# A second, unused product in every pair of recurrence steps: one full-size fp32 matmul of 256 columns, overwritten by the outer products

## The chip, the cores and the metric

One Trainium2 chip, of which the kernel uses one core. The metric is the device time of one execution in microseconds. Engines: PE (TensorE, matmuls; PEld are its weight loads), DVE (VectorE), ACT (ScalarE), POOL (GpSimd), SP (SyncE, which issues DMAs).

## The reference, cut to what matters

The reference is a block of three parts on a batch of 8 sequences of 512 tokens with 128 channels: half a mixture-of-experts layer, a recurrent mixer, and half the same expert layer again. The change lies in the recurrence of the mixer:

```python
def step(s, t):
    x_t, b_t, c_t = t
    s = jnp.clip(s * A + b_t[:, None, :] * x_t[:, :, None], -10.0, 10.0)
    y = jnp.sum(c_t[:, None, :] * s, axis=-1)
    return (s, y)
_, ys = jax.lax.scan(step, s0, xs)
y = ys.transpose(1, 0, 2) * jax.nn.silu(z)
```

`s` has 8 sequences x 128 channels x 32 states, and 512 steps follow one another. `x_t` comes from a projection, a causal convolution with four taps and a SiLU; `b_t` and `c_t` are projections of it. All arithmetic is fp32.

## The kernel before

The kernel is written by hand, engine by engine: each engine has its own list of instructions, in program order, and waits on semaphores. There is no scheduler. Its stages: a normalization, routing and the experts; the entry of the mixer; `scan` (line 816), the recurrence; the end of the mixer with two normalizations; routing and the experts again; the last sum.

In `scan` a **step** is one of the 512 times, a **pair** two steps, a **quad** four (128 of them) and a **chunk** 32 steps or 8 quads (16 of them). The state lies as 128 partitions (8 sequences x 16 states) x 2 halves x 128 channels.

- **VectorE** runs the recurrence itself: for each step and half, L1083 multiplies the old state with the decay into `sc_scaled`, and L1091 adds the outer product out of a PSUM bank, clips, and writes the new state. Four such operations make a step, each waits for the one it needs.
- **TensorE** makes the outer products `b_t x_t` ahead of time, in `outer(q)` (L908): for each of the quad's two pairs and each half one product on 32 rows of the array (the rows that belong to the pair, `32 * r`) and all 128 columns, with 256 moving columns, into that pair's PSUM bank `u_bank[pair % 4]`. Before the first half the engine waits until the steps of four pairs ago have left the bank (L905). `contract(q)` (L923) is the sum over states: eight products on 128 rows x 32 columns for a quad whose steps are done.
- In between, TensorE's list carries the preparation of the next chunk: two convolution taps behind quads 0 and 1 of a chunk each (L863), two transposing products and two of `b` behind quad 3 (L871, L873), four for `c` behind quad 5 (L881); and for the chunk's output two turning products behind quad 2 (L812) and one gate projection behind quad 4 (L888). All of these use the whole array.
- **ScalarE** and **GpSimd** move and prepare what lies between; they are mostly idle.

TensorE's order within a chunk is: `outer(q + 1)`, `contract(q - 1)`, and then whatever of the preparation belongs to quad q. It is set by the loop at L931. Two `outer` groups stand ahead of it or at its beginning, before the first contraction.

An fp32 product appears as two matmul records in the profile (512 outer products, 1,024 records of L908).

Of the kernel before, what the change touches and what calls it, by code (L numbers as in the profile page):

```python
# [22 lines left out]
BATCH, L, D = 8, 512, 128  # L23
# [784 lines left out]
def turn_y(pe, T, bank):  # L808

    out = bank[:, 0:BATCH * CH].rearrange("p (b t) -> p b t", b=BATCH)  # L810
    for m in range(CH // BLK):
        last = pe.matmul(out[:, :, m * BLK:(m + 1) * BLK], T.ys[:, m, :], T.order[:], start=True, stop=True)  # L812
    return last


def scan(nc, T):
# [6 lines left out]
    with ExitStack() as ctx:  # L823
# [29 lines left out]
        u_bank, y_bank, side, decay_bank, prep = T.bank[0:4], T.bank[4], T.bank[5], T.bank[6], T.bank[7]  # L853
        decay = decay_bank[:, 0:HALVES * D].rearrange("p (h d) -> p h d", h=HALVES)

        with nc.Block() as block:
            @block.tensor
            def _(pe):
                def convolve(k, taps):
                    if taps[0] == 0 and k >= 1:  # L860
                        pe.wait_ge(c_taken, k * HALVES)
                    for tap in taps:
                        made = pe.matmul(prep[:, 0:BATCH * CH], T.conv_diag[:, tap, :], T.xa[:, :, k * CH + tap:k * CH + tap + CH],  # L863
                                         start=(tap == 0), stop=(tap == 3))
                    if taps[-1] == 3:
                        made.then_inc(conv_made, 1)

                def project_x(k):
                    pe.wait_ge(xc_made, k + 1)
                    for m in range(BLKS):  # L870
                        pe.matmul(prep[:, m * D:(m + 1) * D], xc[:, m, :, :, :].rearrange("p s a b -> p (s a b)"), T.ident[:], start=True, stop=True)  # L871
                    for m in range(BLKS):
                        last = pe.matmul(prep[:, BLKS * D + m * ST:BLKS * D + (m + 1) * ST], xc[:, m, :, :, :].rearrange("p s a b -> p (s a b)"), T.b_t[:], start=True, stop=True)  # L873
                    last.then_inc(xb_made, 1)

                def project_c(k):
                    pe.wait_ge(xd_made, k + 1)
                    pe.wait_ge(b_taken, k + 1)
                    for h in range(HALVES):
                        for m in range(BLKS):  # L880
                            last = pe.matmul(prep[:, (h * BLKS + m) * P:(h * BLKS + m + 1) * P], T.c_rep[:, h, :, :].rearrange("p b n -> p (b n)"),  # L881
                                             xc[:, m, :, :, :].rearrange("p s a b -> p a s b"), start=True, stop=True)
                    last.then_inc(c_product, 1)

                def project_z(k):
                    if k >= 1:
                        pe.wait_ge(y_copied, k)
                    pe.matmul(side[:, 0:BATCH * CH], T.in_t[:, D:2 * D], tokens[:, :, k * CH:(k + 1) * CH],  # L888
                              start=True, stop=True).then_inc(z_made, 1)

                def turn(k):
                    pe.wait_ge(z_taken, k + 1)
                    pe.wait_ge(y_taken, BLKS * (k + 1))
                    turn_y(pe, T, side).then_inc(y_turned, 1)

                def outer(q):

                    if q % (CH // Q) == 0:
                        pe.wait_ge(xd_made, q // (CH // Q) + 1)
                        pe.wait_ge(wb_made, (q // (CH // Q) + 1) * HALVES)  # L900
                    m = q // 4 % (2 * BLKS)
                    for h in range(HALVES):
                        for pair in (2 * q, 2 * q + 1):
                            if h == 0 and pair >= 4:
                                pe.wait_ge(steps, 8 * (pair - 3))  # L905
                            r, a = pair % 4, pair // 4 % 2
                            rows = slice(32 * r, 32 * r + 32)
                            last = pe.matmul(u_bank[pair % 4][:, h * 256:(h + 1) * 256], wb[rows, m, h, a, :],  # L908
                                             xd[rows, m, :, :].rearrange("p i d -> p (i d)"), start=True, stop=True)
                            if h == 1:  # L910
                                last.then_inc(u_made, 1)

                def contract(q):

                    if q % (CH // Q) == 0:
                        pe.wait_ge(cm_made, (q // (CH // Q) + 1) * BLKS * HALVES)
                    if q % 4 == 0 and q >= 4:
                        pe.wait_ge(y_taken, q // 4)
                    pe.wait_ge(steps, 16 * (q + 1))
                    for h in range(HALVES):  # L920
                        for v in range(4):
                            t = 4 * q + v
                            last = pe.matmul(y_bank[32 * v:32 * v + 32, 0:D], cm[:, t % (2 * CH), h, :], state[:, t % RING_T, h, :],  # L923
                                             start=(q % 4 == 0 and h == 0), stop=(q % 4 == 3 and h == 1))
                    last.then_inc(y_made, 1)

                convolve(0, range(4))
                project_x(0)
                project_c(0)
                outer(0)  # L930
                for q in range(QUADS):  # L931
                    k, j = divmod(q, CH // Q)
                    if q + 1 < QUADS:
                        outer(q + 1)
                    if q >= 1:
                        contract(q - 1)
                    if k + 1 < NCH:
                        if j == 0:
                            convolve(k + 1, (0, 1))
                        if j == 1:  # L940
                            convolve(k + 1, (2, 3))
                        if j == 3:
                            project_x(k + 1)
                        if j == 5:
                            project_c(k + 1)
                    if j == 2 and k >= 1:
                        turn(k - 1)
                    if j == 4:
                        project_z(k)
                contract(QUADS - 1)  # L950
# [257 lines left out]
```

## Time and profile before

| | us |
|---|---|
| median of 3 runs (902.15 to 913.31) | 906.42 |
| profiled execution | 907.64 |
| its span | 906.2 |
| PE busy | 702.1 (77%) |
| DVE busy | 660.1 (73%) |
| POOL busy | 322.6 (36%) |
| ACT busy | 209.9 (23%) |
| mean granted TensorE clock | 0.756 |

The busy times are sums over stages with different limits. The recurrence takes about half of the span, from 236.9 us, where the first outer product begins, to 679 us, where the last contraction ends. A busy TensorE may run at either of two clocks: the granted clock is given as a share of 2.4 GHz, 1.00 or 0.50 (1.2 GHz), and a window that holds both shows a value between. The time that a matmul row gives includes the tail of the pipeline; what one group costs the next is read from start to start.

### The profile page before, as it was taken

The numbers are of one execution on the slowest core, as the hardware profiler recorded it, in microseconds if no ns is written. First come the engines' busy times: TensorE is split into PE (matmuls) and PEld (weight loads), VectorE is DVE, ScalarE is ACT, GpSimd is POOL, SyncE is SP. The second block draws the span as 40 slices with busy tenths as digits, with TensorE's granted clock in tenths as the row PEclk, the third lists the DMA queues.
The fourth block names the chain that finished last, engine by engine and source line by source line (L and its number), as shares of the span: only waits on it lengthen the run. The fifth ranks groups of instructions, "written<-read, shape, count | busy, mean of one in ns | idle before, by whom it ended". The sixth has DMA issues, their size and how long they took to land. (4 is left out here: it accounts for less than half of the span.)

```text
span 906.2 us, 15758 instructions
## 1 busy us (share of the span) xinstructions
PE 702.1 (77%) x5257; PEld 517.1 (57%) x5257; DVE 660.1 (73%) x2893; ACT 209.9 (23%) x615; POOL 322.6 (36%) x382
## 2 busy tenths in 40 slices
PE   5448877607899999999999999999994544768760
PEld 4437876603566665666666666666654443767750
DVE  7663444355489999999999999999998966344434
ACT  3213333315211111111101111101103521344330
POOL 0067777520322112222112222112203506777652
PEclk9998889957658766788766787667857555999895
DMA  9501112130000000000000000000000110111116
GB/s 278 138 18 45 45 44 47 33 94 0 1 1 1 2 1 2 2 2 1 2 1 1 2 2 1 1 2 1 2 1 1 47 46 22 44 47 41 40 37 185
DMA packets 38607, 29.01 MB, mean 32 GB/s; under 512 B 4448, under 2 KB 35008, under 8 KB 38528
## 3 DMA queue, kind: packets, MB, share of 16 engines
q1 hardware_dynamic: 33056, 17.75, 7.2%
q0 software_dynamic: 4992, 10.23, 4.2%
q8 instruction: 42, 0.69, 0.3%
q14 instruction: 37, 0.30, 0.1%
q10 hardware_dynamic: 480, 0.04, 0.0%
HBM read 16.61 MB, written 11.40 MB: 31 GB/s over the span
## 5 line engine op out<-in xcount | busy, mean ns | idle before, releaser
L1091 DVE CUSTOM_DVE_ANT_0 sc_state<-sc_scaled,bank 128x128 f32<-128x128 f32 x1024 | 245.8, 281 | 32.0 <-PE bank L908 31.0
L1083 DVE TENSOR_TENSOR sc_scaled<-sc_state,bank 128x128 f32<-128x128 f32 x1024 | 243.5, 278 | 0.0
L908 PE MATMUL bank<-sc_xd,sc_wb 32*128 32x256 f32 x1024 | 222.4, 520 | 13.8 <-DVE sc_state L1091 13.1
L908 PEld LDWEIGHTS bank<-sc_xd,sc_wb 32*128 32x128 f32 x1024 | 134.1, 244 | 74.7 <-DVE sc_state L1091 52.3
L654 PE MATMUL bank<-e_weights,e_hidden 128*128 128x128 f32 x624 | 95.2, 301 | 46.3 <-ACT e_hidden L679 32.4
L679 ACT ACTIVATE e_hidden<-bank,e_weights 128x128 f32<-128x128 f32 x312 | 88.5, 371 | 143.8 <-PE bank L645 104.6
L654 PEld LDWEIGHTS bank<-e_weights,e_hidden 128*128 128x128 f32 x624 | 85.0, 211 | 52.8 <-ACT e_hidden L679 37.0
L923 PE MATMUL bank<-sc_state,sc_cm 128*32 128x128 f32 x2048 | 107.6, 343 | 1.3 <-DVE sc_state L1091 1.3
L737 POOL DMA_INDIRECT ffn_out<-e_outs,give_to x78 | 88.1, 1129 | 43.3 <-DVE e_outs L704 26.8
L1051 POOL TENSOR_TENSOR xt<-sc_yc,z 128x256 f32<-128x256 f32 x15 | 11.0, 730 | 255.4 <-ACT sc_yc L1000 255.4
L923 PEld LDWEIGHTS bank<-sc_state,sc_cm 128*32 128x32 f32 x2048 | 61.1, 132 | 63.3 <-DVE sc_scaled L1083 30.1
L732 POOL DMA_INDIRECT e_rows<-tokens,take_from x78 | 84.5, 1083 | 32.3 <-issue 21.9
L645 PE MATMUL bank<-e_xt,e_weights 128*128 128x128 f32 x624 | 93.9, 300 | 0.0
L704 DVE TENSOR_TENSOR e_outs<-bank,e_weights 128x128 f32<-128x128 f32 x78 | 22.7, 291 | 91.6 <-remote 53.4
L645 PEld LDWEIGHTS bank<-e_xt,e_weights 128*128 128x128 f32 x624 | 87.3, 216 | 0.0
L694 DVE COPY e_weights<-tables 128x1156 f32 x78 | 61.4, 787 | 32.9 <-issue 32.2
L204 PE MATMUL bank<-ident,xn 128*128 128x128 f32 x96 | 23.2, 401 | 56.6 <-DVE xn L182 50.6
L863 PE MATMUL bank<-xa,conv_diag 128*128 128x256 f32 x128 | 65.0, 664 | 1.0 <-PEq L383 1.0
L204 PEld LDWEIGHTS bank<-ident,xn 128*128 128x128 f32 x96 | 17.8, 210 | 63.6 <-DVE xn L182 44.9
L863 PEld LDWEIGHTS bank<-xa,conv_diag 128*128 128x128 f32 x128 | 37.3, 321 | 20.1 <-issue 14.3
L987 ACT ACTIVATE ys<-bank 128x128 f32<-128x128 f32 x32 | 8.9, 278 | 162.7 <-PE bank L923 162.7
L1045 POOL TENSOR_TENSOR sc_cm<-sc_cr,mask_b 128x128 f32<-128x128 f32 x64 | 27.3, 459 | 34.5 <-ACT sc_cr L979 34.4
(171 smaller groups left out, 667.0 us busy)
## 6 DMA issues: line engine op xcount, KB each, us to landing
tokens<-xn SPq DMA_DIRECT2D x8, 512.0 KB, 4.5
x<-L_attn_x SPq DMA_DIRECT2D x4, 512.0 KB, 6.2
tables<-L_ffn_W SPq DMA_DIRECT2D x1, 2048.0 KB, 9.3
tables<-L_ffn_W SPq DMA_DIRECT2D x8, 256.0 KB, 7.0
rb_got<-ffn_out SPq DMA_DIRECT2D x4, 512.0 KB, 6.7
rl_got<-ffn_out SPq DMA_DIRECT2D x4, 512.0 KB, 6.0
out<-x SPq DMA_DIRECT2D x4, 512.0 KB, 3.2
e_rows<-tokens,take_from POOLq DMA_INDIRECT x78
```

Of the source, the lines that this page charges most:

```text
L204: last = pe.transpose(banks[(2 * g + half) % len(banks)][:, n % 4 * P:(n % 4 + 1) * P], T.xn[:, self.tiles[g][n], :], T.ident[:])
L645: last = pe.matmul(up[r % 2][:, c * P:(c + 1) * P], weights[r % AHEAD][:, c * P:(c + 1) * P], xt[r % AHEAD][:], start=True, stop=True)
L654: last = pe.matmul(down[r % 2][:, 0:D], hidden[r % 2][:, c, :], weights[r % AHEAD][:, W2_AT + c * D:W2_AT + (c + 1) * D], start=(c == 0), ...
L679: made = act.activation(hidden[r % 2][:, c, :], up[r % 2][:, c * P:(c + 1) * P], ACT.Gelu, bias=weights[r % AHEAD][:, B1_AT + c:B1_AT + c ...
L694: dve.tensor_copy(weights[r % AHEAD][:], flat[:, bass.ds(e * WROW, WROW)]).then_inc(w_made, 1)
L732: pool.indirect_dma_start(rows[i % RING][:], None, tokens, bass.IndirectOffsetOnAxis(ap=T.take_from[:, i:i + 1], axis=0)).then_inc(loaded[ ...
L737: pool.indirect_dma_start(ffn_out, bass.IndirectOffsetOnAxis(ap=T.give_to[:, n:n + 1], axis=0), outs[n % RING][:], None).then_inc(stored[n ...
L863: made = pe.matmul(prep[:, 0:BATCH * CH], T.conv_diag[:, tap, :], T.xa[:, :, k * CH + tap:k * CH + tap + CH], start=(tap == 0), stop=(tap ...
L908: last = pe.matmul(u_bank[pair % 4][:, h * 256:(h + 1) * 256], wb[rows, m, h, a, :], xd[rows, m, :, :].rearrange("p i d -> p (i d)"), star ...
L923: last = pe.matmul(y_bank[32 * v:32 * v + 32, 0:D], cm[:, t % (2 * CH), h, :], state[:, t % RING_T, h, :], start=(q % 4 == 0 and h == 0), ...
L1083: dve.tensor_tensor(scaled[:, h, :], state[:, old, h, :], decay[:, h, :], ALU.mult).then_inc(steps, 1)
L1091: dve._custom_dve(ADD_CLIP, out=state[:, new, h, :], in0=scaled[:, h, :], in1=u_bank[pair % 4][:, at:at + D], s0=10.0, s1=-10.0).then_inc( ...
```

## The change

In `outer`, ahead of a pair's first outer product and behind its wait, one more product is made: the identity as the stationary operand, on all 128 rows and columns, and the 256 columns of `T.in_t` (a weight table that is never written during the recurrence) as the moving one. It goes into the first 256 columns of the pair's bank, which the outer product of the first half then overwrites. That makes 256 added products; the result is unchanged.

```diff
@@ -904,6 +904,8 @@
                             if h == 0 and pair >= 4:
                                 pe.wait_ge(steps, 8 * (pair - 3))
                             r, a = pair % 4, pair // 4 % 2
+                            if h == 0:
+                                pe.matmul(u_bank[pair % 4][:, 0:2 * D], T.ident[:], T.in_t[:], start=True, stop=True)
                             rows = slice(32 * r, 32 * r + 32)
                             last = pe.matmul(u_bank[pair % 4][:, h * 256:(h + 1) * 256], wb[rows, m, h, a, :],
                                              xd[rows, m, :, :].rearrange("p i d -> p (i d)"), start=True, stop=True)
```

Engine PE, a stretch of a chunk before the change, quads 0 and 1 with their taps: `bank<-sc_xd,sc_wb` is the outer product, `bank<-sc_state,sc_cm` the contraction, `x4` counts products.

```order
L863 MATMUL bank<-xa,conv_diag 128x256 x2
L908 MATMUL bank<-sc_xd,sc_wb 128x256 x4
L923 MATMUL bank<-sc_state,sc_cm 32x128 x8
L863 MATMUL bank<-xa,conv_diag 128x256 x2
L908 MATMUL bank<-sc_xd,sc_wb 128x256 x4
L923 MATMUL bank<-sc_state,sc_cm 32x128 x8
```

The same engine and place after it; the added product is now line 908, the outer product line 910, the contraction line 925.

```order
L863 MATMUL bank<-xa,conv_diag 128x256 x2
L908 MATMUL bank<-in_t,ident 128x256
L910 MATMUL bank<-sc_xd,sc_wb 128x256
L908 MATMUL bank<-in_t,ident 128x256
L910 MATMUL bank<-sc_xd,sc_wb 128x256 x3
L925 MATMUL bank<-sc_state,sc_cm 32x128 x8
L863 MATMUL bank<-xa,conv_diag 128x256 x2
L908 MATMUL bank<-in_t,ident 128x256
L910 MATMUL bank<-sc_xd,sc_wb 128x256
```

Four outer products stood in a row; now a product on the full array stands ahead of the first and between the first and the other three.

## Rows read from the trace of the kernel before

**Rows 1.** Page, costliest groups: busy us, mean ns of one | idle before, releaser.

```profile
L1091 DVE CUSTOM_DVE_ANT_0 sc_state<-sc_scaled,bank 128x128 f32<-128x128 f32 x1024 | 245.8, 281 | 32.0 <-PE bank L908 31.0
L1083 DVE TENSOR_TENSOR sc_scaled<-sc_state,bank 128x128 f32<-128x128 f32 x1024 | 243.5, 278 | 0.0
```

**Rows 2.** Waits, 260 to 690 us: total us, times, longest.

```profile
DVE sc_state L1091 <- PE bank L908: 20.2, 29, 1.8
```

**Rows 3.** Timeline, VectorE: start us, us, engine line op, count.

```profile
399.78 0.48 DVE L1091 CUSTOM_DVE_ANT_0 sc_state<-sc_scaled,bank 128x128 f32<-128x128 f32 x2
...
406.27 0.48 DVE L1091 CUSTOM_DVE_ANT_0 sc_state<-sc_scaled,bank 128x128 f32<-128x128 f32 x2
```

**Rows 4.** Timeline, TensorE, at full clock; idle before in brackets.

```profile
281.47 0.71 PE L812 MATMUL bank<-order,ys 128*128 128x128 f32 x4
282.11 1.13 PE L908 MATMUL bank<-sc_xd,sc_wb 32*128 32x256 f32 x8
283.17 0.65 PE L923 MATMUL bank<-sc_state,sc_cm 128*32 128x128 f32 x16
283.75 0.71 PE L871 MATMUL bank<-ident,sc_xc 128*128 128x128 f32 x4
...
284.75 1.13 PE L908 MATMUL bank<-sc_xd,sc_wb 32*128 32x256 f32 x8
...
286.39 0.70 PE L888 MATMUL bank<-xt,in_t 128*128 128x256 f32 x2
287.02 1.28 PE L908 MATMUL bank<-sc_xd,sc_wb 32*128 32x256 f32 x8
288.23 0.65 PE L923 MATMUL bank<-sc_state,sc_cm 128*32 128x128 f32 x16
288.81 1.16 PE L881 MATMUL bank<-sc_xc,c_rep 128*128 128x128 f32 x8
...
293.67 2.07 PE L908 MATMUL bank<-sc_xd,sc_wb 32*128 32x256 f32 x6 [0.85 <-DVE sc_state L1091]
```

**Rows 5.** Timeline, TensorE, at half clock.

```profile
257.59 1.22 PE L888 MATMUL bank<-xt,in_t 128*128 128x256 f32 x2
...
299.93 2.08 PE L863 MATMUL bank<-xa,conv_diag 128*128 128x256 f32 x4
301.93 2.08 PE L908 MATMUL bank<-sc_xd,sc_wb 32*128 32x256 f32 x8
303.94 1.08 PE L923 MATMUL bank<-sc_state,sc_cm 128*32 128x128 f32 x16
304.95 2.08 PE L863 MATMUL bank<-xa,conv_diag 128*128 128x256 f32 x4
```

**Rows 6.** Timeline, TensorE, the start of the recurrence.

```profile
236.93 2.04 PE L908 MATMUL bank<-sc_xd,sc_wb 32*128 32x256 f32 x16 [0.25 <-POOL sc_wb L1035]
238.90 1.14 PE L863 MATMUL bank<-xa,conv_diag 128*128 128x256 f32 x4
240.30 0.69 PE L908 MATMUL bank<-sc_xd,sc_wb 32*128 32x256 f32 x2 [0.27 <-DVE sc_state L1091]
```

**Rows 7.** Windows: length, busy of PE, PEld, DVE, ACT, POOL; PEclk, DMA, GB/s.

```profile
245.00:279.00 34.00, 34.00 (x221) 21.29 (x221) 28.95 (x144) 3.45 (x10) 5.45 (x9) 0.50 0.00 1
281.00:291.00 10.00, 10.00 (x117) 7.21 (x117) 10.00 (x50) 2.93 (x8) 4.51 (x7) 1.00 0.01 2
292.50:294.00 1.50, 0.65 (x4) 0.33 (x4) 1.50 (x9) 0.00 (x0) 0.18 (x1) 0.80 0.00 0
294.00:306.50 12.50, 12.50 (x78) 7.75 (x76) 12.21 (x62) 0.28 (x1) 0.00 (x0) 0.50 0.01 2
306.00:307.50 1.50, 1.50 (x7) 0.82 (x7) 1.32 (x7) 0.43 (x2) 0.00 (x0) 0.65 0.00 0
```

**Rows 8.** Taps of chunk 14 (timeline); L923's first and last start.

```profile
627.41 2.08 PE L863 MATMUL bank<-xa,conv_diag 128*128 128x256 f32 x4
L923 PE MATMUL bank<-sc_state,sc_cm x2048: 272/297/423, 243.7 to 678.4; 128*32 128x128 f32 x187
```

## The prediction

> **What bounds the kernel now.** I read the page's groups first, then the waits, then VectorE's and TensorE's timelines, and the granted clock last. Names: a quad is four steps, a chunk is 32 steps or eight quads, and one fp32 product leaves two matmul records. The two groups with most busy time are VectorE's two operations of the recurrence, 1,024 each [rows 1]; the step is serial, so VectorE is the first candidate. Its operation starts at 399.78 and again, eight steps later, at 406.27 [rows 3]: 6.49 / 8 = 0.811 us a step, 3.24 us a quad, 25.9 us a chunk. The chunk really lasts longer: the convolution taps of chunk 2 begin at 299.93 [rows 5], those of chunk 14, the last with any, at 627.41 [rows 8], so (627.41 - 299.93) / 12 = 27.3 us. The missing 1.4 us a chunk is VectorE waiting for L908: 20.2 us in all after 260 us [rows 2].
>
> TensorE's rows have two regimes. At full clock (281 to 291 us, granted 1.00) the mean is high and each group is short; at half clock (245 to 279, and 294 to 306.5, granted 0.50) the engine is busy for every microsecond too, 34.00 of 34.00, and does less [rows 7]. From start to start I read, at full clock [rows 4]: outer group (four products) 282.11 to 283.17 = 1.06; contraction 288.23 to 288.81 = 0.58; L812 0.64; L871 with L873 1.00; L888 0.63. Where the next start is not shown I take the tail off the busy time, 0.07 as the outer group has it (1.13 busy for 1.06): L881 1.16 - 0.07 = 1.09, two taps 1.14 - 0.07 = 1.07 [rows 4, 6]. A chunk of TensorE at full clock is 8 x (1.06 + 0.58) + 4 x 0.535 + 0.64 + 1.00 + 0.63 + 1.09 = 18.6 us, well below VectorE's 25.9. That cover of 7.3 us a chunk is what the change spends. At half clock the same rows are: outer group 2.01, contraction 1.01, two taps 2.00, and L888 1.22 less the tail, 1.15 [rows 5]; TensorE then falls behind, and that makes the 1.4 us wait.
>
> **The change part by part.** It adds 256 products on 128 rows x 128 columns with 256 moving columns, two per quad, and moves one outer product. Nothing is removed. No DMA, no queue of SP or POOL and no semaphore is touched; the wait on the steps now stands ahead of the added product, in the same place of the queue.
>
> *The added product.* Its nearest row is L888: same 128 rows, same 256 columns, alone between a contraction and an outer group: 0.63 us at full clock, 1.15 at half [rows 4, 5]. Two per quad: 1.26.
>
> *The outer product it cuts off.* Now four outer products take 1.06, while the two taps, two full products in a row, take 1.07 [rows 4, 6]: so two pairs of steps, which lie in different 32 rows of the array, run side by side, and the group costs what two products in series cost. After the change the order is full, outer, full, outer x3. A full product uses all rows, so the first outer product of a quad has nobody beside it. Its price stands in the trace once: the lone one at 240.30 took 0.69 busy, 0.62 without the tail [rows 6]. The remaining three have two in series in one row group and the third beside them: 1.06.
>
> So a quad's group goes from 1.06 to 0.63 + 0.62 + 0.63 + 1.06 = 2.94, that is +1.88, and a chunk's TensorE time from 18.6 to 33.6 us. That exceeds VectorE's 25.9: **TensorE becomes the bound**, also in the cheapest quad (2.94 + 0.58 = 3.52 against 3.24). The four banks let it run ahead by under two quads, which evens out quads but gives nothing on average.
>
> One rule of the Trainium skill is weighed here. The rows show that a product costs more where its neighbour uses other parts of the array: L888, alone, 0.63, against 1.07 / 2 = 0.53 in the run of taps [rows 4, 6]. The Trainium skill, TensorEngine Tiling (Array Packing), section Key Properties, says that changing the tiling mode drains the engine, while changing the tile does not. By it each of the three switches added per quad carries such a drain; the trace agrees, with that 0.10 us.
>
> *The bounds of one product.* Below: 0.53 (the run of taps [rows 6]). Above at full clock: 0.70, L888's whole busy time [rows 4]. I take 0.63, since that row has the same neighbours. With 0.53 for all three, a quad gains 1.59 and the chunk is 31.3; with 0.70, +2.10 and 35.4.
>
> *The clock.* I assume full clock nearly throughout. The rows: it stayed at half for all of 245 to 279 though TensorE never rested [rows 7], so being busy is not enough. It rose behind a contraction and inside the pair of taps that begins at 304.95 (0.65 over 306.00 to 307.50, the engine never idle) and fell around 293 (0.80 over 292.50 to 294.00), after outer products, a contraction and 0.85 us of waiting for VectorE [rows 4, 7]. While it was high, each quad carried one operation on the full array, the least of them L888, 0.63 us of the 2.42 between 286.39 and 288.81, 26% [rows 4]. After the change every quad has 1.26 of 3.52, 36%, and no more idle time. The Trainium skill, TensorE: Matmul & The Clock Gate, Part 1, says that activity releases the throttle and idle time brings it back; by it a TensorE that never rests stays at 2.4 GHz. The 34 us of a busy engine at half clock [rows 7] disagree, so the assumption rests on the share of full-array work, not on that rule.
>
> *The sum.* Chunks 1 to 14: (33.6 - 27.3) x 14 = +88. Chunk 0 lasts from 238.90 to 299.93 - 27.3 = 272.6 now, 33.7 us [rows 5, 6], mostly at half clock: 33.6 after, so 0. Chunk 15 runs from 627.41 + 27.3 = 654.7 to about 678.7, where the last contraction starts at 678.4 [rows 8]: 24.0 now. After, it is 33.6 less taps 2.14, L871 and L873 1.00 and L881 1.09, so 29.4: +5. The two opening groups take 1.97 (236.93 to 238.90 [rows 6]), four pairs side by side; after, 2 x 2.94 = 5.9 at full and about twice that at half clock; between them, +7. Sum +100. Against the profiled execution of 907.6 us (span 906.2; the median of three runs is 906.4, the same) that gives **1008 us**. Stages outside the recurrence are untouched; the projection behind it may start at full clock, about 1 us, left out.
>
> **The rivals.**
> *A. The clock still drops.* Half-clock prices per chunk [rows 5]: group 3 x 1.15 + 2.01 = 5.46 (the lone outer product taken like L888), contraction 1.01, taps 4.00, and L812, L871, L873, L888 and L881 together at about twice their 3.36, some 6.2: 8 x 6.47 + 10.2 = 62.0 us. At half of the time each, a chunk is 2 / (1/33.6 + 1/62.0) = 43.6, and the sum is 16.3 x 14 for the middle chunks, 10 for chunk 0, 14 for chunk 15 and 7 for the opening, +259, about 1165 us. For it: the 34 us at half clock with a busy engine, and more half-density outer time per quad. Against: 36% full-array time. Chance 0.15.
> *B. Switches cost nothing.* The Trainium skill, TensorE: Matmul & The Clock Gate, Step-by-step, says that the next weights load while the current product runs. As a mechanism of this kernel: every full and lone product costs the 0.53 of the run of taps [rows 6], the chunk is 31.3, and the sum 4.0 x 14 - 2 (chunk 0) + 3 (chunk 15) + 5 (opening) = +62, **970 us**. Against it: L888's 0.63. Chance 0.10.
> *C. The product hides, and the clock stays up: faster.* VectorE then bounds every chunk at 25.9: 1.4 x 14 plus the 7.8 that chunk 0 loses give -28, 880 us. It decides where TensorE's chunk stays under 25.9, that is where an added product, with what it displaces, costs under (25.9 - 18.6) / 16 = 0.46 us. The cheapest row is 0.53 without any displaced product. Chance 0.03.
> *D. Just hidden.* An all-in price between 0.46 and 0.62 (a chunk of up to 28.6 us) leaves the time within 2% (18 us, about what a measurement of this kernel can tell from no change). It needs the lone outer product to be free. Chance 0.04. That the product is dropped by the build I count in here; the order of instructions shows it standing.
>
> **How the numbers follow.** The forecast, TensorE-bound at full clock, has 0.68: its own range is 975 to 1037 (from just above B's 0.53 to 0.70 per product: 35.4 gives 8.1 x 14 + 2 + 7 + 7 = +129). Up to two chunks of it at half clock add 2 x 28.4, up to 1065 from the middle value. The range 962 to 1085 holds the forecast, B, and the mildest part of A (0.03 of 0.15): 0.68 + 0.09 + 0.03 = 0.80. Faster by over 2%: C, 0.03. Within 2%: 0.04. Slower: 0.93.
>
> **What would show it.** TensorE's idle time inside the recurrence near zero; VectorE waiting for the outer products' line some 6 to 8 us a chunk instead of 1.4; 33 to 34 us between sets of taps; the added line at 0.63 us from start to start and the outer product behind it alone; granted clock 1.00 from about 245 us to the end of the recurrence. The prediction is wrong if the added line's starts lie 1.15 apart from the next (clock low, rival A), if a lone product costs 0.53 or starts beside a full one (B), or if VectorE still waits only some 1 us a chunk (C, D).

## The result and the profile after

The changed kernel takes 990.2 us (median of 10 executions, 981.67 to 997.97), the kernel before 905.3 us in the same comparison: ratio 1.0926, 95% interval 1.0878 to 1.0975. Predicted were 1008 us, with a range of 962 to 1085. The profiled execution has a span of 986.5 us, 80.3 us more than before.

The page's groups of the changed kernel (busy us, mean ns of one | idle before, releaser), to be held against [rows 1]:

```profile
L1093 DVE CUSTOM_DVE_ANT_0 sc_state<-sc_scaled,bank 128x128 f32<-128x128 f32 x1024 | 245.9, 281 | 110.1 <-PE bank L910 109.8
L1085 DVE TENSOR_TENSOR sc_scaled<-sc_state,bank 128x128 f32<-128x128 f32 x1024 | 243.6, 278 | 0.0
L910 PE MATMUL bank<-sc_xd,sc_wb 32*128 32x256 f32 x1024 | 235.9, 417 | 0.0
L908 PE MATMUL bank<-in_t,ident 128*128 128x256 f32 x512 | 173.1, 420 | 0.8 <-POOL sc_wb L1037 0.8
```

VectorE's own work is what it was: 281 and 278 ns each. Its idle time ahead of the state's update went from 32.0 to 110.1 us, 109.8 of it for TensorE's outer products: 6.9 us in each of the 16 chunks, within the 6 to 8 of the forecast. The difference is +78.1 us of the +80.3. TensorE's outer products do not wait at all.

The timeline of TensorE in the changed kernel (start us, busy us, operation, records), one quad without preparation and one with taps in front:

```profile
254.54 0.70 PE L908 MATMUL bank<-in_t,ident 128*128 128x256 f32 x2
255.17 0.69 PE L910 MATMUL bank<-sc_xd,sc_wb 32*128 32x256 f32 x2
255.79 0.70 PE L908 MATMUL bank<-in_t,ident 128*128 128x256 f32 x2
256.42 1.12 PE L910 MATMUL bank<-sc_xd,sc_wb 32*128 32x256 f32 x6
257.48 0.65 PE L925 MATMUL bank<-sc_state,sc_cm 128*32 128x128 f32 x16
258.05 0.71 PE L871 MATMUL bank<-ident,sc_xc 128*128 128x128 f32 x4
...
277.83 1.14 PE L863 MATMUL bank<-xa,conv_diag 128*128 128x256 f32 x4
278.82 0.59 PE L908 MATMUL bank<-in_t,ident 128*128 128x256 f32 x2
279.34 0.69 PE L910 MATMUL bank<-sc_xd,sc_wb 32*128 32x256 f32 x2
...
310.36 1.14 PE L863 MATMUL bank<-xa,conv_diag 128*128 128x256 f32 x4
```

From start to start the first quad reads 0.63, 0.62, 0.63, 1.06 and 0.57: 3.51 us, against 1.64 for a quad without preparation in [rows 4] (282.11 to 283.75) and VectorE's 3.24. The 2.42 that the prediction names holds the gate projection too. The first outer product stands alone for 0.62 us; the other three run in 1.06. From taps to taps a chunk takes 310.36 - 277.83 = 32.53 us; before it was 27.3.

Windows of the changed kernel (length, busy of PE, PEld, DVE, ACT, POOL; PEclk, DMA, GB/s), against [rows 7]:

```profile
236.00:247.00 11.00, 11.00 (x26) 5.91 (x26) 6.55 (x32) 0.00 (x0) 2.58 (x5) 0.50 0.01 2
248.00:759.00 511.00, 508.80 (x4009) 305.58 (x4010) 412.71 (x2014) 59.20 (x169) 94.20 (x152) 1.00 0.01 1
```

TensorE's clock rose at about 247 us and stayed at 2.4 GHz for the whole rest of the recurrence; before, it alternated between both levels, with a mean of 0.73 of the full clock over 255 to 663 us. TensorE is busy for 508.80 of the 511 us, VectorE for 412.71.

### The profile page after: what moved, and what is told of

It reads as the page before. It is cut to its first block and busy times, and to the rows that moved or that the text cites. A ratio compares the mean times of both kernels' runs of the same rounds, so it can differ in the third digit from the quotient of the medians.

```text
span 986.5 us, 16782 instructions
## 1 busy us (share of the span) xinstructions
PE 789.6 (80%) x5769; PEld 550.2 (56%) x5769; DVE 662.5 (67%) x2893; ACT 210.5 (21%) x615; POOL 324.5 (33%) x382
## 5 line engine op out<-in xcount | busy, mean ns | idle before, releaser
L1093 DVE CUSTOM_DVE_ANT_0 sc_state<-sc_scaled,bank 128x128 f32<-128x128 f32 x1024 | 245.9, 281 | 110.1 <-PE bank L910 109.8
L910 PE MATMUL bank<-sc_xd,sc_wb 32*128 32x256 f32 x1024 | 235.9, 417 | 0.0
L910 PEld LDWEIGHTS bank<-sc_xd,sc_wb 32*128 32x128 f32 x1024 | 124.5, 185 | 93.8 <-issue 86.5
L908 PE MATMUL bank<-in_t,ident 128*128 128x256 f32 x512 | 173.1, 420 | 0.8 <-POOL sc_wb L1037 0.8
L654 PE MATMUL bank<-e_weights,e_hidden 128*128 128x128 f32 x624 | 93.8, 298 | 51.1 <-ACT e_hidden L679 33.6
L908 PEld LDWEIGHTS bank<-in_t,ident 128*128 128x128 f32 x512 | 81.1, 191 | 54.6 <-DVE sc_state L1093 31.2
L925 PE MATMUL bank<-sc_state,sc_cm 128*32 128x128 f32 x2048 | 82.3, 279 | 1.6 <-DVE sc_state L1093 1.6
L925 PEld LDWEIGHTS bank<-sc_state,sc_cm 128*32 128x32 f32 x2048 | 48.2, 109 | 43.6 <-DVE sc_state L1093 32.7
L204 PE MATMUL bank<-ident,xn 128*128 128x128 f32 x96 | 23.7, 410 | 58.4 <-DVE xn L182 52.4
```

The lines of the kernel that those rows point to most:

```text
L204: last = pe.transpose(banks[(2 * g + half) % len(banks)][:, n % 4 * P:(n % 4 + 1) * P], T.xn[:, self.tiles[g][n], :], T.ident[:])
L654: last = pe.matmul(down[r % 2][:, 0:D], hidden[r % 2][:, c, :], weights[r % AHEAD][:, W2_AT + c * D:W2_AT + (c + 1) * D], start=(c == 0), ...
L908: pe.matmul(u_bank[pair % 4][:, 0:2 * D], T.ident[:], T.in_t[:], start=True, stop=True)
L1093: dve._custom_dve(ADD_CLIP, out=state[:, new, h, :], in0=scaled[:, h, :], in1=u_bank[pair % 4][:, at:at + D], s0=10.0, s1=-10.0).then_inc( ...
```

## The experiments

Each kernel is an edit of the changed kernel; most edit the added product, L908. Ratios are against the kernel before, run beside them on the same chip.

**Both products first.** The same 256 products, but the two of a quad together ahead of the four outer products:

```diff
+                    for pair in (2 * q, 2 * q + 1):
+                        if pair >= 4:
+                            pe.wait_ge(steps, 8 * (pair - 3))
+                        pe.matmul(u_bank[pair % 4][:, 0:2 * D], T.ident[:], T.in_t[:], start=True, stop=True)
                     for h in range(HALVES):
                         for pair in (2 * q, 2 * q + 1):
-                            if h == 0 and pair >= 4:
-                                pe.wait_ge(steps, 8 * (pair - 3))
                             r, a = pair % 4, pair // 4 % 2
-                            if h == 0:
-                                pe.matmul(u_bank[pair % 4][:, 0:2 * D], T.ident[:], T.in_t[:], start=True, stop=True)
```

> The same 256 products as in the change, but both of a quad stand ahead of its four outer products, so no outer product is cut off from its neighbour. Theory (TensorE bound at full clock; half of the price is the lone outer product and the switches of the array's shape): two products in series 1.06 and the four outer products 1.06, group 2.12 instead of 2.94, a chunk 8 x 2.70 + 4.97 - 0.6 = 26.0 us, the same as VectorE's 25.9: 880 to 893 us, faster than the kernel before because the granted clock stays at 1.00. Rival (each added product costs its 0.94 us wherever it stands): about 990 us, as the change. Rival (the clock drops when TensorE has to wait for VectorE): a chunk of 27 to 35 us, 907 to 1020 us.

Measured: 890.2 us (882.91 to 892.6), ratio 0.9821, interval 0.9774 to 0.9868. Its TensorE timeline:

```profile
301.09 1.14 PE L863 MATMUL bank<-xa,conv_diag 128*128 128x256 f32 x4
302.07 1.02 PE L905 MATMUL bank<-in_t,ident 128*128 128x256 f32 x4
303.02 1.13 PE L910 MATMUL bank<-sc_xd,sc_wb 32*128 32x256 f32 x8
...
321.69 1.13 PE L905 MATMUL bank<-in_t,ident 128*128 128x256 f32 x4
322.75 1.13 PE L910 MATMUL bank<-sc_xd,sc_wb 32*128 32x256 f32 x8
323.82 0.64 PE L925 MATMUL bank<-sc_state,sc_cm 128*32 128x128 f32 x16
...
327.09 1.14 PE L863 MATMUL bank<-xa,conv_diag 128*128 128x256 f32 x4
```

The two products take 1.06 in series and the four outer products 1.06 again, now with two pairs side by side; the chunk is 327.09 - 301.09 = 26.0 us. The same products, in another place, cost nothing on the path. Its window, to be held against the 0.73 of the kernel before over the same stretch:

```profile
255.00:663.00 408.00, 403.43 (x3957) 276.21 (x3956) 406.20 (x1998) 57.67 (x165) 94.37 (x152) 1.00 0.01 2
```

VectorE is busy for 406.20 of 408 us and the granted clock is 1.00: the kernel is faster than the one before because TensorE no longer falls behind at half clock. The 100 us between this kernel and the change are the order of the same instructions: one outer product made alone and two more changes of the array's shape per quad. That each product costs its 0.94 us wherever it stands is refuted.

**One product per quad**, ahead of the first outer product: `if h == 0:` becomes `if h == 0 and pair % 2 == 0:`.

> Only the product ahead of each quad's first outer product stays (128 of the 256). Theory: group 0.63 + 1.06 = 1.69, TensorE's chunk 22.5 us at full clock, VectorE bound with 25.9: 880 us if the clock stays up. TensorE then waits some 3 us a chunk, and full-array work is 0.63 of 3.24 us; if that lets the clock fall as it does before, half of the time at half clock gives some 32 us a chunk, 975 us. Which of both tells whether one product is enough to hold the clock. Rival (the price is per product and linear): half of the change's +85, 948 us, with VectorE waiting in every quad.

Measured: 886.0 us (880.84 to 887.98), ratio 0.9789, interval 0.9745 to 0.9833. Its window over most of the recurrence (columns as above), and its timeline from taps to taps:

```profile
244.00:649.00 405.00, 395.80 (x3710) 257.27 (x3702) 404.41 (x1991) 58.27 (x167) 94.24 (x152) 1.00 0.01 2
```

```profile
316.61 1.14 PE L863 MATMUL bank<-xa,conv_diag 128*128 128x256 f32 x4
...
342.61 1.14 PE L863 MATMUL bank<-xa,conv_diag 128*128 128x256 f32 x4
```

The chunk is 26.0 us, VectorE is busy for 404.41 of 405 us, and the clock is at 1.00 throughout: one product per quad holds it. Half of the products do not cost half of the time; the price is not linear.

**64 moving columns** in place of 256 (`[:, 0:64]` in bank and table).

> The change with 64 moving columns instead of 256 in each added product; places and number the same. Theory: the lone outer product (0.62) and the switches stay, the stream shrinks: the added line 0.3 us from start to start, group 0.3 + 0.62 + 0.3 + 1.06 = 2.3, chunk 27.4 us, 905 to 920 us at full clock; if the clock falls because less full-array work is left, 960 to 1050. Rival (the stream of 256 columns is the whole price): a quarter of the +85, 927 us, and an outer group's other parts at 1.06 in sum.

Measured: four executions between 984 and 1201 us, with mean granted clocks of 0.66 to 0.83, so the median of 1081.8 is only a mark. The profiled one is the fastest, 984.5 us. Its timeline at full clock:

```profile
314.26 0.43 PE L908 MATMUL bank<-in_t,ident 128*128 128x64 f32 x2
314.63 0.69 PE L910 MATMUL bank<-sc_xd,sc_wb 32*128 32x256 f32 x2
315.25 0.43 PE L908 MATMUL bank<-in_t,ident 128*128 128x64 f32 x2
315.62 1.13 PE L910 MATMUL bank<-sc_xd,sc_wb 32*128 32x256 f32 x6
316.67 0.64 PE L925 MATMUL bank<-sc_state,sc_cm 128*32 128x128 f32 x16
```

Its window over most of the recurrence (columns as above):

```profile
256.00:720.00 464.00, 464.00 (x3722) 316.37 (x3722) 385.18 (x1882) 56.26 (x161) 92.15 (x149) 0.88 0.01 1
```

A quarter of the columns costs 0.37 instead of 0.63 us, and the lone outer product stays at 0.62: a group of 2.41 us where 2.3 was expected. So at full clock most of the change's price does not lie in the added columns. Yet the kernel did not get faster, and was far from the 905 to 920 us expected at full clock: the granted clock of the profiled execution is 0.88 over 256 to 720 us, in which TensorE never rested. An estimate from these rows: at full clock a chunk would be 32.5 - 8 x 0.53 = 28.3 us, and at 0.88 it is 28.3 / 0.88 = 32.1, nearly the change's own. In the other three executions the mean granted clock of the whole run was lower, 0.66 to 0.80 against 0.83, and they took 1022 to 1201 us.

**32 rows.** Each added product on the rows of its own pair only (`T.ident[32 * r:32 * r + 32, :]`, the same rows of `T.in_t`).

> The added products, in their places, on the 32 rows of their own pair instead of all 128 (32 rows of the same two tables). Theory: no change of the array's shape, the two pairs run side by side, group 6 streams of 0.216 + 0.2 = 1.5 us at full clock; but these are not full-array work, so the clock falls as in the kernel before or more: granted mean in the recurrence 0.5 to 0.75, chunk 30 to 41 us, 950 to 1100 us. Rival (any busy TensorE holds the clock): clock 1.00, chunk 25.9, 880 us.

Measured: four executions, one of 981.5 us with a mean granted clock of 0.75, three of 1015.6 to 1028.5 us with 0.71 to 0.72. The profiled one took 1015.6 us.

```profile
305.52 1.23 PE L908 MATMUL bank<-in_t,ident 32*128 32x256 f32 x4
306.54 1.92 PE L911 MATMUL bank<-sc_xd,sc_wb 32*128 32x256 f32 x8
308.39 1.08 PE L926 MATMUL bank<-sc_state,sc_cm 128*32 128x128 f32 x16
```

Its window over most of the recurrence (columns as above):

```profile
256.00:720.00 464.00, 463.27 (x3462) 316.27 (x3461) 359.16 (x1759) 51.96 (x149) 85.50 (x138) 0.68 0.01 1
```

The two pairs lie side by side throughout: six products take 2.87 us at half clock (305.52 to 308.39), where the change's group took 5.45 at that clock, from 238.88 to the taps at 244.33. But the granted clock is 0.68 with a TensorE that is busy for 463.27 of 464 us. A busy TensorE does not hold 2.4 GHz; the same columns on all 128 rows do.

**Less contraction.** The change, with the contraction over the first half of the states only (`for h in range(1)` in `contract`).

> The change, with half of the contraction's products left out (those of the second half of the states, so y lacks 16 of the 32 states): four products a quad instead of eight, VectorE's work the same. Theory (TensorE is the bound in the changed kernel): each quad gets shorter by what those products cost, 0.57 - 0.35 = 0.22 us from start to start, 1.75 us a chunk, about 28 us in all: 962 us. Rival (VectorE waits for the latency of semaphores or of one late product, not for TensorE's throughput): no change, 988 us.

Measured: 969.4 us (967.09 to 980.87), ratio 1.0702, interval 1.0635 to 1.077.

```profile
304.83 0.70 PE L908 MATMUL bank<-in_t,ident 128*128 128x256 f32 x2
...
308.12 0.70 PE L908 MATMUL bank<-in_t,ident 128*128 128x256 f32 x2
...
311.42 1.14 PE L863 MATMUL bank<-xa,conv_diag 128*128 128x256 f32 x4
...
342.19 1.14 PE L863 MATMUL bank<-xa,conv_diag 128*128 128x256 f32 x4
```

The quad is 3.29 us and the chunk 30.77, which is 1.76 less than the change's, as expected for a kernel that TensorE bounds. The whole gained some 20 us, not 28. Chunks 1 to 15 at 1.76 would be 26. The clock rose here only at about 256 us instead of 247, so that chunk 0, from its taps at 244.95 on, took 311.42 - 30.77 - 244.95 = 35.7 us, against 33.5 in the change. The remaining 3 us lie at the two ends of the recurrence.

**Pair by pair.** Full, outer, outer, full, outer, outer: the two loops of `outer` swapped.

> The change with both outer products of a pair made directly behind its added product, one pair after the other: full, outer, outer, full, outer, outer. The same instructions. Theory (an outer product costs its own stream unless another pair's stands beside it, with no full product between them): two in series per pair, group 2 x (0.63 + 0.84) = 2.94 if the pair's two products cost 0.84 together (0.32 + 2 x 0.216 + 0.09), or 2 x (0.63 + 1.06) = 3.38 with four streams of 0.216 each: one outer product of 256 columns is two streams, so I take 3.38, a chunk 36.0 us, about 1045 us. Rival (the order within the group does not matter, only the count of products): 988 us.

Measured: 1044.6 us (1036.51 to 1045.92), ratio 1.146, interval 1.1399 to 1.1521; 1045 was expected.

```profile
315.93 0.70 PE L908 MATMUL bank<-in_t,ident 128*128 128x256 f32 x2
316.56 1.13 PE L910 MATMUL bank<-sc_xd,sc_wb 32*128 32x256 f32 x4
317.62 0.70 PE L908 MATMUL bank<-in_t,ident 128*128 128x256 f32 x2
318.25 1.13 PE L910 MATMUL bank<-sc_xd,sc_wb 32*128 32x256 f32 x4
319.30 0.65 PE L925 MATMUL bank<-sc_state,sc_cm 128*32 128x128 f32 x16
```

Two outer products in the same 32 rows take 1.06 us, as long as four in two row groups. The instructions are those of the change; only what can run beside what differs, and it is worth 54 us. The rival that the order within the group does not matter is refuted.

**Three quads of a chunk.** One product, only where no full-array work of the chunk's own stands near: `if h == 0 and pair % 2 == 0 and q % 8 in (7, 0, 1):`.

> One added product per quad, and only in the three quads of a chunk that have no full-array work of their own (between the c projection and the next taps, where the clock fell in the kernel before): 48 of the 256 products. Theory (the clock falls there for want of full-array work, not for the 0.85 us of idle time): it stays at 1.00 from its first rise on, VectorE bound at 26.0 us a chunk; the opening may still run at half clock up to 280 us, so 880 to 892 us. Rival (the idle time of TensorE, which is longer here than in the version with one product in each quad, lets the clock fall): as before, 900 to 910 us.

Measured: 895.6 us (889.99 to 903.53), ratio 0.9864, interval 0.982 to 0.9908: slower than the 880 to 892 expected, faster than the 900 to 910 of the rival.

```profile
315.59 0.69 PE L910 MATMUL bank<-sc_xd,sc_wb 32*128 32x256 f32 x2
316.50 1.12 PE L910 MATMUL bank<-sc_xd,sc_wb 32*128 32x256 f32 x6 [0.22 <-DVE sc_state L1093]
```

Its window over most of the recurrence (columns as above):

```profile
265.00:636.00 371.00, 353.89 (x3265) 220.17 (x3255) 370.41 (x1826) 53.83 (x155) 86.52 (x141) 1.00 0.01 2
```

From 265 to 636 us the clock never fell, though TensorE was idle for 17 us of it, in waits like the 0.22 us shown. So waiting for VectorE is not by itself what brought the clock down in the kernel before; the missing full-array work in those three quads was needed for the fall. What it costs against one product in each quad lies at the two ends. The clock was at full up to about 250 us, fell in chunk 0, where two outer groups in a row have no full-array work near them and TensorE waited 0.90 us for VectorE, and came back at about 264; and it fell again after 636 us, where the last chunk has no taps.

**128 columns, one per quad**, in all quads.

> One added product per quad in all quads, with 128 moving columns instead of 256. Theory: if half of the full-array work of that version still holds the clock, VectorE bound, 880 to 886 us; if not, the clock falls in each chunk as before and the added 0.4 us per quad makes it 905 to 960 us. No theory of mine says which; the cheaper product tells how near that version stands to the edge.

Measured: 933.8 us (925.89 to 950.51), ratio 1.024, interval 1.0185 to 1.0295.

```profile
327.72 0.69 PE L910 MATMUL bank<-sc_xd,sc_wb 32*128 32x256 f32 x2
328.91 2.07 PE L910 MATMUL bank<-sc_xd,sc_wb 32*128 32x256 f32 x6 [0.50 <-DVE sc_state L1093]
```

Its window over most of the recurrence (columns as above):

```profile
271.00:667.00 396.00, 388.18 (x3362) 266.55 (x3362) 364.67 (x1792) 53.86 (x155) 88.28 (x144) 0.80 0.01 1
```

The clock falls again in nearly every chunk, mostly at the same place as in the kernel before (an outer group takes 2.07 us from 328.91 on). Half of the columns changes the gain of 2% of the one-per-quad version into a loss of 2%, the second of the two outcomes that were expected.

**Nothing in the opening.** The change, and the one-per-quad version, without the products of the two groups ahead of the recurrence: `and q >= 2` added to the condition.

> The change without the added products in the two outer groups that stand before the recurrence begins; all later ones stay. Theory (the opening costs the changed kernel 8.8 us because 5.49 us groups at half clock stand before VectorE's first step): the two groups take about 2 us again, 5 to 9 us less than the change, about 981 us, if the clock rises as early afterwards. Rival (the products of the opening bring the clock's rise at 247 us, without them the first chunk runs at half clock as before): that chunk has 62 us less what it shares, 10 to 25 us more than the change, 1000 to 1015 us.

> The version with one product per quad, again without those of the two opening groups: the candidate for the best. Theory: 3 to 4 us less than the version with them (886), 882 us, with the clock at 1.00 from about 245 us on. Rival (the first rise comes later): 886 to 895 us.

Measured: the change without them 979.1 us (976.12 to 979.29), ratio 1.0779, interval 1.0695 to 1.0862, against 1.0926 with them; one per quad without them 883.6 us (880.29 to 889.38), ratio 0.9751, interval 0.9687 to 0.9816. The opening of the first:

```profile
235.07 1.96 PE L910 MATMUL bank<-sc_xd,sc_wb 32*128 32x256 f32 x16 [0.82 <-POOL sc_wb L1037]
236.96 1.98 PE L863 MATMUL bank<-xa,conv_diag 128*128 128x256 f32 x4
238.78 0.59 PE L908 MATMUL bank<-in_t,ident 128*128 128x256 f32 x2
```

The two groups take 1.9 us again, and the clock is at full from about 238.7 us. From its first outer product to the taps the opening takes 1.9 us against the change's 10.7, 8.9 less; from the first outer product to the last start of the contraction it is 9.5 less, and the medians differ by 11 us. The opening's term is shown for the change, and the rival that the opening's products bring the clock's rise is refuted. That the one-per-quad version gains too is not: its interval overlaps the one with the opening's products. It is the fastest version found, 2.5% ahead of the kernel before.

## Why the prediction was right, and where it was off

**TensorE becomes the bound: right.** VectorE's idle time ahead of the state's update, TensorE's busy share and the kernel with less contraction, which got shorter, all say so.

**The prices: right for a quad without preparation.** 0.63 + 0.62 + 0.63 + 1.06 was forecast and is what the trace shows at full clock; the lone outer product, read from one row [rows 6], is as long as forecast. The rival that switches cost nothing (B) falls with it: 0.63 where the array's shape changes. But it is half true: behind an operation of the same shape an added product takes 278.82 to 279.34 = 0.52 us. The Trainium skill, TensorEngine Tiling (Array Packing), Key Properties, says that a change of the tiling mode, and not of the tile alone, drains the engine; the trace agrees for the mode with 0.63 against 0.52. The cause behind the 0.1 us stays open: behind the taps the added product's weight load begins at 278.60, 0.22 us ahead of its matmul, and behind an outer product both begin at 279.96, so a load that comes late would cost time at the same places as a drain.

**The chunk: the term that was mis-sized.** 33.6 us was forecast, 32.5 measured. I counted three added switches in every quad, and added the price of the group to unchanged prices of the rest. But in the quads with preparation the change also takes switches away: the preparation's operations use the whole array, and now the added product, of the same shape, follows them in place of an outer product. Taps went from 1.07 to 0.99 (twice a chunk), L812 from 0.64 to 0.55, L888 from 0.63 to 0.54, L881 from 1.09 to 0.99, L871 with L873 from 1.00 to 0.91: 0.5 us. And the added product behind each of the taps, L812, L888 and L881 takes 0.52 in place of 0.63: 0.55 us, with 0.02 behind L873. Together 1.1 us a chunk, 15 us over chunks 1 to 14, which gave +73 where +88 was forecast. The rows of the changed kernel for L888 and the product behind it:

```profile
294.98 0.70 PE L888 MATMUL bank<-xt,in_t 128*128 128x256 f32 x2
295.52 0.59 PE L908 MATMUL bank<-in_t,ident 128*128 128x256 f32 x2
```

**The ends.** The first start of the added product, the first taps and the last start of the contraction in the changed kernel:

```profile
L908 PE MATMUL bank<-in_t,ident x512: 377/379/796, 233.6 to 753.1; 128*128 128x256 f32 x171
244.33 2.08 PE L863 MATMUL bank<-xa,conv_diag 128*128 128x256 f32 x4
L925 PE MATMUL bank<-sc_state,sc_cm x2048: 272/273/297, 249.6 to 757.5; 128*32 128x128 f32 x187
```

For chunk 15 I priced eight outer groups, but TensorE's list runs ahead: behind the place of the taps only six are left. +5 was forecast; between its start, 277.83 + 14 x 32.52 = 733.1, and the last start of the contraction, 757.5, lie 24.4 us, where 678.4 - 654.7 = 23.7 lay before: +0.7. (The 24.0 of the prediction ran to 678.7, past that start.) The opening was +7 in the forecast; from 233.6 to the taps at 244.33 it takes 10.7 against 1.97 us, +8.8, since both groups ran at half clock. Chunk 0 is 33.5 us after and 272.83 - 238.90 = 33.9 before, -0.4 for a forecast of 0. In sum 73 + 0.7 + 8.8 - 0.4 = +82, less 2 us that lie outside the recurrence: the +80 of the spans, where +100 was forecast. Of the 20 us between them 15 are the chunk's term.

**The clock: right in its level, and only in part for the reason that was given.** It stayed at 2.4 GHz from 247 us on, so rival A did not come about. I had set the share of a quad's time that goes to full-array work against the rule that activity releases the throttle (the Trainium skill, TensorE: Matmul & The Clock Gate, Part 1). That being busy is not enough is shown: TensorE was busy for 464 of 464 us with products of 64 columns and for 463 of 464 with products on 32 rows, and was granted 0.88 and 0.68; with one full product of 256 columns per quad it was idle at times and was granted 1.00. By the rule as I read it those two should have kept the full clock. That the share of time is what counts is not shown, and the runs speak against it: at full clock two products of 64 columns took 2 x 0.37 = 0.74 us of each quad and the clock still fell, one product of 256 columns took 0.63 us and it held. So the kind and the size of the work matter, and by what measure stays open.

**Rivals C and D: the border between them was priced rightly.** C asked for an all-in price under 0.46 us per product, D for one between 0.46 and 0.62. The change costs far more. With both products first a product adds 1.06 / 2 = 0.53 us, less some 0.07 for the switches that vanish behind the preparation: 0.46. The chunk came to 26.0 us, VectorE's own pace, and the time to 1.8% less than before. So what was given 0.03 and 0.04 needs only another order of the same instructions, which the prediction did not say.

## What to carry to other kernels

Price an added matmul by what it cuts apart and not by its columns alone: look for products in different row groups that run side by side, do not put a full-array product between them, and put it beside another full-array operation if there is one. Where a TensorE that is off the critical path runs at half clock and falls behind, some unused full-array products in the quads that have none can be worth their time; here 48 to 128 of them gave 1.4 to 2.5%. Measure such a filler at the size at which it is used: half the columns turned the gain into a loss.

## What was not expected of the hardware

- The added product made its full-array neighbours cheaper: the taps, L812, L888, L881 and L871 with L873 each lost some 0.1 us when it took the place of an outer product behind them.
- A shorter unused product made the kernel no faster than the longer one, and in three of four executions slower: 64 columns, 984 to 1201 us, against 982 to 998 us over ten with 256. The mean granted clock was 0.66 to 0.83 over the span, lowest in the longest execution, where the change had 0.89 to 0.92.
- What decides when the clock first rises at the start of the recurrence was not settled: it was 238.7, 247 and 256 us in the change without the opening's products, the change, and the one with less contraction, and the 9 us between the last two go with a chunk 0 that is some 4 us longer than its instructions explain (35.7 against 33.5 - 1.76). Nor does the opening always run at half clock: with the product in three quads of a chunk it ran at full.
